# Graph setup on one core: the 24 lowest dense columns by matrix products of one-hots, and the order of the setup around it

### Which function is being tuned?

```python
# layer 0: ten steps of weighted propagation with self loops
deg_out = segment_sum(w, s); deg_in = segment_sum(w, d)
wn = w * rsqrt(deg_out)[s] * rsqrt(deg_in)[d]
for _ in range(10):
    h = 0.9 * segment_sum(h[s] * wn[:, None], d) + 0.1 * feat
x = layernorm(x + h)
# layer 1: attention over the edges, 8 heads of 8
score = exp(clip((K[src] * Q[dst] / sqrt(8) * E).sum(-1), -5, 5))
x = layernorm(x + segment_sum(V[src] * score, dst))
```

### Which lines change?

It changes the setup alone.

- The 24 lowest columns (`COLS`) are no longer written edge by edge. For tiles 0 to 71 (`COL_TILES`) VectorE makes a mask of the tile's edges over the few columns that it can hold (`SPANS`, at most 6 wide, 218 in all), scaled by the weight, and its outer product with the one-hot of the source's high part; TensorE multiplies this by the one-hot of the low part and sums in five banks, `[source low part, column x source high part]` (97 products). VectorE copies the sums to SBUF, and SP stores them as 12,544 rows of 24 columns (`cols_stored`).
- Tiles 0 to 63 have no scatter any more. Tiles 64 to 139 form one chunk `(19, 2)`: 19 rounds, plain writes of sums, with the edges below column 24 of tiles 64 to 71 sent to trash rows. The additions in memory and chunk (19, 0) are gone; 256 rounds remain, of which 237 are folded as before.
- The clear of the first group leaves out these columns: its rows are columns 24 to 1023, and a small clear covers the spill rows.
- The first chunk's loads have 1, 2 and 4 rounds (`FIRST_LOADS`) in place of 5 and 2. Ahead of the first round the indices are computed for its 28 tiles alone, and for the others (996) after round 6. The copies of the turned weights come after the key arithmetic.
- Digits move to rounds 12 to 14, the counts to rounds 20 to 30; one-hots start at round 15 and are spread evenly over the 241 rounds left; the order of the tiles in the batches is turned so that tiles 0 to 71 are the last nine batches.
- A check is added that each edge in a low column was matched by its mask (`unmatched`); `count_far` becomes `count_low`. The degree sums and the column work use other scratch space.

```diff
-CHUNKS = [(19, 0), (16, 2), (36, 1), (36, 1), (36, 1), (36, 1), (33, 1), (15, 1), (14, 1), (13, 1), (11, 1), (7, 1)]
-SUM_CHUNKS = 2
+CHUNKS = [(19, 2), (36, 1), (36, 1), (36, 1), (36, 1), (33, 1), (15, 1), (14, 1), (13, 1), (11, 1), (7, 1)]
+SUM_CHUNKS = 1
+COLS = 24
+COL_TILES = 72
+COL_WIDE = 6
+FIRST_TILE = 64
 FETCH_AT = 12
-HOT_FROM = 3
+HOT_FROM = 15
 LOAD_ROUNDS = (5, 5, 3)
+FIRST_LOADS = (1, 2, 4)
...
+def column_spans(E, N):
+    spans = []
+    for t in range(COL_TILES + 1):
+        a, b = t * P / E, (t + 1) * P / E
+        low = max(0.0, a - 4.5 * math.sqrt(a * (1 - a) / E))
+        top = b + 4.5 * math.sqrt(b * (1 - b) / E)
+        spans.append((math.floor(N * low * low), min(COLS, math.floor(N * top * top) + 1)))
+    assert spans.pop()[0] >= COLS and all(a < b <= a + COL_WIDE for a, b in spans)
+    assert N * (FIRST_TILE * P / E + 4.5 * math.sqrt(FIRST_TILE * P / E / E)) ** 2 < COLS + 1
+    return spans
...
+    LOADS = [(CHUNK_ORDER[0], sum(FIRST_LOADS[:z]), m) for z, m in enumerate(FIRST_LOADS)]
+    LOADS += [(c, i, min(LOAD_ROUNDS[CHUNKS[c][1]], CHUNKS[c][0] - i)) for c in CHUNK_ORDER[1:] for i in range(0, CHUNKS[c][0], LOAD_ROUNDS[CHUNKS[c][1]])]
...
-    COUNTED_AT, PLACE_AT, NAME_AT = 16, FOLD_ROUNDS + 4, FOLD_ROUNDS + 9
-    PACE = [3 if c == 0 else 2 for c, i in ROUND_OF]
-
+    COUNTED_AT, PLACE_AT, NAME_AT = 30, FOLD_ROUNDS + 4, FOLD_ROUNDS + 9
     def hots_upto(rnd):
-        return sum(PACE[HOT_FROM:rnd + 1]) * HOT_BATCHES // sum(PACE[HOT_FROM:])
+        return max(0, rnd + 1 - HOT_FROM) * HOT_BATCHES // (ROUNDS - HOT_FROM)
...
+    def hot_tile(n, t):
+        return (COL_TILES + n * HB + t) % TILES
+
+    COL_FROM = HOT_BATCHES - COL_TILES // HB
...
-        clear(sp, 0, 0, GROUP).then_inc(dense_cleared[0][0], 16)
+        clear(sp, 0, COLS, GROUP).then_inc(dense_cleared[0][0], 16)
+        at = GROUP_ROW[0] + NT
+        sp.dma_start(dense_v[at:at + SPILL_ROWS, 0:COLS].rearrange("(j p) c -> p j c", p=P), blank[:, 0:SPILL * COLS].rearrange("p (j c) -> p j c", c=COLS)).then_inc(dense_cleared[0][0], 16)
...
+        sp.wait_ge(cols_turned, 1)
+        sp.dma_start(dense_v[GROUP_ROW[0]:GROUP_ROW[0] + NT, 0:COLS].rearrange("(h p) c -> p h c", p=P), columns).then_inc(cols_stored, 16)
...
-                if not CHUNKS[c][1]:
-                    gp.indirect_dma_start(out=dense, out_offset=bass.IndirectOffsetOnAxis(ap=add_idx[:, t:t + 1].bitcast(U32), axis=0),
-                                         in_=add_w[:, t:t + 1], in_offset=None, compute_op=ALU.add).then_inc(added[s], 16)
-                else:
-                    idx = add_idx if folded else dense_idx
-                    gp.indirect_dma_start(out=dense, out_offset=bass.IndirectOffsetOnAxis(ap=idx[:, t:t + 1].bitcast(U32), axis=0),
-                                         in_=add_w[:, t:t + 1], in_offset=None).then_inc(added[s], 16)
+                idx = add_idx if folded else dense_idx
+                gp.indirect_dma_start(out=dense, out_offset=bass.IndirectOffsetOnAxis(ap=idx[:, t:t + 1].bitcast(U32), axis=0),
+                                     in_=add_w[:, t:t + 1], in_offset=None).then_inc(added[s], 16)
...
+        def index_tiles(a, b):
+            d = slice(a, b)
...
+        index_tiles(CHUNK_AT[-1], DENSE_TILES)
+
+        def low_tiles():
+            z = slice(FIRST_TILE, COL_TILES)
+            v.tensor_copy(low_dst, dst_f[:, 0:COL_TILES])
+            v.tensor_scalar(low_keep, dst_f[:, z], float(COLS), -1.0, ALU.is_lt, ALU.add)
+            link(v.scalar_tensor_tensor(low_else, dst_f[:, z], float(COLS), low_trash, ALU.is_lt, ALU.mult))
+            link(v.tensor_tensor(dense_idx[:, z], dense_idx[:, z], low_keep, ALU.bitwise_and))
+            link(v.tensor_tensor(dense_idx[:, z], dense_idx[:, z], low_else, ALU.bitwise_or))
...
+            if n >= COL_FROM:
+                for t in range(HB):
+                    k = hot_tile(n, t)
+                    lo, hi = SPANS[k]
+                    m = hi - lo
+                    if k >= 2:
+                        dve.wait_ge(cols_used, k - 1)
+                    cut(v.scalar_tensor_tensor(col_mask[:, k % 2, 0:m], iota_ps[:, lo:hi], low_dst[:, k:k + 1], w_tab[:, k:k + 1].broadcast_to([P, m]), ALU.is_equal, ALU.mult, accum_out=matched[:, k:k + 1]))
+                    v.tensor_tensor(col_hot[:, k % 2, 0:m, :], hot_hi[:, n % 2, t, 0:NB].unsqueeze(1).broadcast_to([P, m, NB]), col_mask[:, k % 2, 0:m].unsqueeze(2).broadcast_to([P, m, NB]), ALU.mult).then_inc(cols_made, 1)
...
-            if rnd == 0:
+            if rnd == sum(FIRST_LOADS) - 1:
+                index_tiles(FIRST_TILE, CHUNK_AT[-1])
+            if rnd == 12:
                 src_digits()
-            if rnd == 1:
+            if rnd == 13:
                 dst_digits()
-            if rnd == 2:
+            if rnd == 14:
                 dst_steps()
-            if rnd == 6:
+            if rnd == 20:
                 count_outside()
-            if rnd == 8:
+            if rnd == 22:
                 count_beyond()
-            if rnd == 10:
-                count_far()
-            if rnd == 12:
+            if rnd == 24:
+                count_low()
+            if rnd == 26:
                 count_near(1)
-            if rnd == 14:
+            if rnd == 28:
                 count_near(2)
             if rnd == COUNTED_AT:
                 count_negative()
-            if rnd == 20:
+            if rnd == 32:
+                low_tiles()
+            if rnd == 34:
                 read_bad()
+                dve.sem_inc(checks_made, 1)
...
+        for b in range(5):
+            d0, d1 = 5 * b, min(5 * b + 5, COLS)
+            (d0, d1, part), = column_parts(d0, d1)
+            last = v.tensor_copy(columns[:, :, d0:d1].rearrange("p h d -> p d h"), part.rearrange("p (d h) -> p d h", h=NB))
+        last.then_inc(cols_turned, 1)
+
+        cut(v.scalar_tensor_tensor(low_dst, low_dst, float(COLS), w_tab[:, 0:COL_TILES], ALU.is_lt, ALU.mult))
+        cut(v.tensor_tensor(matched, matched, low_dst, ALU.not_equal))
+        v.tensor_reduce(unmatched, matched, AX, ALU.add).then_inc(unmatched_counted, 1)
...
+            if n >= COL_FROM:
+                for t in range(HB):
+                    k = hot_tile(n, t)
+                    lo, hi = SPANS[k]
+                    pe.wait_ge(cols_made, k + 1)
+                    for d0, d1, part in column_parts(lo, hi):
+                        last = mm(part, hot_lo[:, n % 2, t, :], col_hot[:, k % 2, d0 - lo:d1 - lo, :].rearrange("p d h -> p (d h)"), start=False, stop=end, skip_group_check=True)
+                    last.then_inc(cols_used, 1)
```

138 lines of the change are left out of this document (75 added, 63 removed).

### What did one profiled run look like?

One profiled execution on the slowest core, in us unless ns is written; L12 is line 12 of the kernel. 1 busy time (PEld: TensorE's weight loads), 2 busy tenths in 40 slices (PEclk: granted clock), 3 DMA queues, 4 the chain that ended last, 5 costly groups with the idle time before them and its releaser, 6 DMA issues.

```text
span 9811.0 us, 144509 instructions
## 1 busy us (share of the span) xinstructions
PE 8199.2 (84%) x50331; PEld 4388.2 (45%) x50331; DVE 4937.7 (50%) x14443; ACT 5555.9 (57%) x7289; POOL 7177.9 (73%) x7703
## 2 busy tenths in 40 slices
PE   4777506999999999999999999999999866666666
PEld 4767402333333333333333333333333465655665
DVE  9999702444444444444344443444434555566666
ACT  2444205777777777777777777777777611111111
POOL 6777777767777777677777777767777577777776
PEclk5555558999999999999999999999999777777676
DMA  9983516999999999999999999989999755555554
GB/s 374 370 312 111 133 0 240 347 312 345 347 309 349 312 343 346 311 349 317 339 348 308 347 322 333 347 309 348 336 317 343 225 151 147 144 145 143 146 144 119
DMA packets 1399247, 2670.74 MB, mean 272 GB/s; under 512 B 684538, under 2 KB 702877, under 8 KB 1398384
## 3 DMA queue, kind: packets, MB, share of 16 engines
q1 hardware_dynamic: 978576, 2245.87, 64.2%
q0 software_dynamic: 248000, 261.74, 11.1%
q10 hardware_dynamic: 171936, 153.78, 5.2%
HBM read 2428.16 MB, written 232.42 MB: 271 GB/s over the span
## 4 chain that ended last, share of the span: by engine, by line
PE 45%; POOL 30%; issue 12%; DVE 9%; DMA 3%; ACT 1%; SPq 0%; DVEq 0%; POOLq 0%; ACTq 0%
PE banks L2410 37%; POOL arena L1679 15%; POOL arena L1663 12%; PE banks L2461 4%; DVE arena L1964 4%; DVE arena L2031 3%; POOL dense L1639 2%; PE banks L2454 1%; POOL dense L1635 1%; DMA arena<-node_rows,src_idx 1%; PE banks L2378 1%; DMA arena<-dense 1%; PE banks L2492 0%; ACT arena L1714 0%; DMA arena<-in_edge_weight_dram 0%
## 5 line engine op out<-in xcount | busy, mean ns | idle before, releaser
L1663 POOL DMA_INDIRECT arena<-node_rows,src_idx x4800 | 4530.1, 944 | 1627.9 <-issue 1450.6
L1735 ACT ACTIVATE arena<-arena 128x1024 f32<-128x1024 f32 x4900 | 4761.6, 1044 | 1690.3 <-DMA arena<-dense 1535.0
L2410 PE MATMUL banks<-arena,u_sb 128*64 128x512 f32 x11760 | 2611.5, 595 | 399.5 <-ACT arena L1735 399.4
L2410 PE MATMUL banks<-arena 128*64 128x512 f32 x12240 | 2714.7, 594 | 19.5 <-ACT arena L1735 19.4
L1679 POOL DMA_INDIRECT arena<-kv_rows,src_idx x1568 | 1486.1, 948 | 548.3 <-issue 477.6
L2410 PEld LDWEIGHTS banks<-arena,u_sb 128*64 128x64 f32 x11760 | 841.3, 138 | 1872.0 <-issue 1784.5
L2145 DVE TENSOR_SCALAR arena<-banks,rel,w_tab 128x128 f32<-128x128 f32 x4800 | 1603.2, 403 | 122.8 <-DVE arena L2162 97.6
L2410 PEld LDWEIGHTS banks<-arena 128*64 128x64 f32 x12240 | 876.5, 137 | 1544.5 <-issue 1461.9
L1639 POOL DMA_INDIRECT dense<-arena x1012 | 984.9, 973 | 381.8 <-issue 323.0
L2378 PE MATMUL banks<-arena 128*128 128x98 f32 x3136 | 720.6, 423 | 354.2 <-ACT arena L1714 342.9
L1814 ACT ACTIVATE banks<-arena 128x64 f32<-128x64 f32 x196 | 44.6, 228 | 1678.0 <-DVEq L2288 1678.0
(11 more groups left out here) (247 smaller groups left out, 5763.4 us busy)
## 6 DMA issues: line engine op xcount, KB each, us to landing
arena<-dense SPq DMA_DIRECT2D x3550, 512.0 KB
dense<-blank SPq DMA_DIRECT2D x10, 13056.0 KB, 108.4
arena<-in_dst_dram SPq DMA_DIRECT2D x195, 512.0 KB
arena<-node_rows,src_idx POOLq DMA_INDIRECT x4800
dense<-blank SPq DMA_DIRECT2D x1, 51200.0 KB, 240.8
arena<-in_edge_attr_dram SPq DMA_DIRECT2D x195, 256.0 KB
...
```

The costliest lines, as they stand in the source:

```text
L1663: gp.indirect_dma_start(out=rows_in[:, n % ROWS, s, :], out_offset=None, in_=node_rows[k % 2], in_offset=bass.IndirectOffsetOnAxis(ap=src_ ...
L1735: nc.scalar.activation(planes[:, q % PLANES, half, :], ring[:, n % SLOTS, :], ACT.Relu, scale=-1.0 if half else 1.0).then_inc(planes_act, 1)
L2410: done = mm(banks[h * D:(h + 1) * D, sum_slot(k, g), :], u, rows[:, h * 512:(h + 1) * 512], start=first, stop=last, tile_position=(0, h * ...
```

### How fast was the old version?

| | us |
|---|---|
| median of 3 runs | 9817.76 |
| lowest and highest | 9807.52, 9823.56 |
| profiled execution | 9812.78 |
| its span | 9811.0 |
| granted TensorE clock, mean share of the span | 0.853 |
| busy: PE, DVE, ACT, POOL | 8199.2, 4937.7, 5555.9, 7177.9 |
| first steps' work on TensorE begins | 1554.2 |

### What did the forecast say?

The setup was taken to be bound by GpSimd's queue of scatter DMAs. Tail -127.2 and front -2 give -129: profiled 9684 from 9812.78, or 9689 against the median; range 9670 to 9713.

### What happened to the run time?

New time over old: 0.989, so faster.

The changed kernel takes 9710.75 us (median of 4 runs, 9702.62 to 9711.46), against 9818.78 for the kernel before in the same session (9807.52 to 9823.56). The ratio is 0.989, 95% interval 0.9873 to 0.9907, so it is 1.1% faster. The profiled execution took 9702.62, 110.2 less than that of before (9812.78). All of it lies in the setup: the last spill scatter starts at 1430.42 instead of 1540.22, 109.8 earlier, and from there to the end both take 8272 us (9702.62 - 1430.42 = 8272.20; 9812.78 - 1540.22 = 8272.56).

What follows compares the result with a forecast made beforehand.

Steps and rivals of the forecast that it cites:

- Tail, number and price: GpSimd's queue from round 237: 84 DMAs, 83 spacings of 1.263 us, 104.8 us instead of 232.05, saving 127.2.
- costs nothing unless landings slow by 3 us: Tail rounds wait for their stream's previous scatter, issued 5 us before; a landing normally takes 2 us, so no cost.
- signs of being wrong: Pauses over 1 us between scatters behind round 237, VectorE ending after 1400, or wider scatter spacing from 169 to 1308 us.
- Front: Setup's start to round 237: of about 20 us offered, 5 gained by round 18, 3 lost to counts; net 2.
- where it waits anyway: VectorE's moved wide operations cost GpSimd's scatters 10 us, mostly before round 18, where GpSimd was taken to wait.
- Columns: VectorE and TensorE column work (58 and 82 us) and store finish by 1345, before GpSimd's 1411; 66 us cover, cost nothing.
- "even": New two-input column products on VectorE stop scatters as much as the removed L2016 did: no net change.
- Group 0's clear: Rival, chance 0.05: clear with 4000-byte rows slows and delays round 129; at a third of the rate, 9986 us.
- rival D: Chance 0.03: no gain, as the new column check fails and the general program runs, or the column store outlasts its cover.
- the ten steps: Propagation steps behind the setup: time from last scatter to the end unchanged within 10 us.
- Rival A: Setup's front: the early start arrives whole, -146 us in all, 9672; chance 0.14.
- Rival B: GpSimd loses all 28 us of moved wide operations, or repeatedly catches VectorE after round 18; 9699 to 9714, chance 0.18.

Runs made afterwards that it cites:

- the eight kernels without the slow landings: Follow-up variants of the changed kernel writing thrown-away edges of tiles 64 to 71 apart, not in adjacent words; round 237 to last scatter about 104.8 us.
- the controlled pair: Changed kernel with trash 4 KB apart and `u` factors from PSUM, new front against old; 9681.95 against 9680.14 us, last scatter 9.8 us earlier with the new.
- three-repairs kernel: Changed kernel with trash 4 KB apart, `u` factors from PSUM, last group's clears cut at columns 96 and 576; 9672.13 us, ratio to before 0.9862.

### Why was the prediction right, and where it was off?

The sign and the range held: 9710.75 lies in 9670 to 9713, but near its upper end, 22 us above 9689. By the steps; of the two terms of the sum the tail's was right for the reasons given, but for landings that it had no price for, and in the front the start of round 18 was right by luck:

- **Tail, number and price.** Right to 0.1 us: 83 spacings of 1.263 make 104.8, and 104.8 is what the eight kernels without the slow landings take. In the changed kernel it was 122.6. The step that failed is the sentence that a landing "costs nothing unless landings slow by 3 us". It named the condition and gave it no price, though the change makes scatters that the trace of before has none of: all 128 words next to each other. That is 17.8 us, nearly the whole miss. One of the prediction's own signs of being wrong is fulfilled by it: pauses of over 1 us between scatters behind round 237.
- **Front.** Round 7 was put at 101 and came at 102.68, for the reason given, the clear. Round 18 was put at 164 and came at 163.80, but its reason was wrong, and the number is luck. The step that failed is that round 18 starts when VectorE is done with its load, "whatever GpSimd could do": VectorE was done at 151.30, not at 164, and GpSimd waited for nothing. The same point had the collisions cost nothing ahead of round 18, "where it waits anyway". They were 8.5 us in all (3.5 in the kernel before; 10 more were forecast), and the 5.6 of them behind round 7 are what puts round 18 at 164 and not at 158. So the two errors cancelled: a wait that did not exist, and a loss put at nothing. From round 18 to 237 the changed kernel then needs 4.9 us more than the kernel before (1144.04 against 1139.15), another of the prediction's signs of being wrong, where it had 3: 3.4 more from round 18 to 60, of which 2.4 are pauses behind the 110th scatters, 2.3 less from there to round 201, and 3.8 more behind that. These pauses I had not seen. Before and changed kernel have the same sum of them (19.3 and 19.5), so they don't enter the result at round 237, but they doubled the worth of the front in the controlled pair.
- **Columns.** The cover held with room: last copy at 1261.9 (forecast: by 1303), store down at 1281 (by 1345). The doubled 18.8 us that I allowed for the store was not needed: it took 18.7 us as against 18.8. The Trainium skill (DMA: Bandwidth & Descriptors, "Specifications") has the engine read, modify and write under 512 B; the rows of both stores are under that, so they can't separate it. TensorE's 82 us were 60, in a stretch with a mean granted clock of 0.71 where I had the 0.50 of 1.2 GHz, and VectorE's 58 were 50. The 82 were also not well priced: 3.06 ns a column and 0.16 us each make 81, and they give 1.36 us, not 1.20, for the product of 393 columns they were taken from. The word "even" was wrong: beside the removed product scatters are lengthened by 0.6 us in all, beside the new ones (L2028, L2029) by 3.5, and between rounds 201 and 237 the changed kernel loses 3.8 us more than before. With it the changed kernel has 0.3 us left at round 237 instead of 2.
- **Group 0's clear, rival D, the ten steps.** Round 129 did not wait for the clear, the changed program is the one that ran, and behind the setup nothing moved (8272.2 against 8272.6).
- **Rival A** did not come, for one of the two reasons given: 27.4 and 10.4 us of waiting for clears. The other, the release one load at a time, cost GpSimd 1.8 us, at 69.63, and not on the path, since the clear's wait came behind it. Even with the clears split in the three-repairs kernel round 18 comes at 158.80, 10.2 us earlier than before and not 20.
- **Rival B** did not come: 8.5 us of lengthened scatters ahead of round 18, not 28, and no starving of GpSimd by VectorE behind it.

In sum: 17.8 for the landings and 1.7 for front and columns, less 0.4 in the ten steps, are the 19 us between 9684 and the profiled 9702.62; the other 3 are the place of that execution in its own spread (8 below its median, where that of before was 5 below).
